# Products with w2 in an adaptive layer + FFN kernel: float32 on four column tiles in place of split float32r

## The chip, the cores and the metric

The kernel runs on one core of a Trainium2 chip. A core has TensorE for matrix products (in the profile PE, and PEld for its weight loads), VectorE (DVE), ScalarE (ACT), GpSimd (POOL) and SyncE (SP), which only issues transfers here. The metric is the device time of the whole program in microseconds (us), as the median of several runs.

## The reference

Shapes: x is 8 x 1024 x 512, cond 8 x 512, w1 512 x 512, w2 512 x 8192, base and the FFN weight 512 x 512, all float32.

```python
ae = layernorm(cond) * ln_g + ln_b
h = gelu(ae @ w1 + b1)                       # 8 x 512
xw = h @ w2 + b2                             # 8 x 8192: two sides of 512 x rank 8
x_a, x_b = split(xw, 2), each reshaped to (8, 512, 8)
layer = base[None] + einsum('bdr,bkr->bdk', x_a, x_b)
y = x + einsum('btc,bco->bto', x, layer)
# FFN: y and its weight scaled to float8_e4m3fn by their largest magnitudes, multiplied,
# unscaled, bias added, rounded to bfloat16
out = x + ffn(y)
```

The `x +` of y is done by adding one to the diagonal of base; the last line's x is loaded a second time at the end.

## The kernel before

Features lie on the 128 partitions, in KC = 4 groups of 128. There are two large stages. First the 8 batches are multiplied by their own layer (x_layer, L903: per batch 2 halves x 4 output chunks x 4 feature groups x 3 products of float32r parts, 96 matmuls), and the results stay in the buffer y (16 MB). Then, after the largest magnitude of all of y is known, the FFN runs over the 8 batches and the output is stored.

Ahead of both stands the stage that the change is about, the making of the low-rank factors:

- cond is normalised by DVE into ae (L535 to L540). PE transposes it with ident (L831), which POOL prepares, and DVE applies ln_g and ln_b into ae_t (L546). PE multiplies by w1 (L838, 16 float32 matmuls, two records each), ACT applies Gelu into h_t (L381).
- w2 (16 MB) comes in 16 slices of 1 MB, one for each side and rank (`SLICES`), each with 8 KB in a row for each partition. The slices land in the room of y, at most four in flight (L246 to L254, SP).
- To multiply in float32r without loss, a slice is split: ACT copies it rounded into part_hi (L374), DVE subtracts into part_lo (L552), both in halves of 128x1024, with two pairs of buffers in turn. ACT waits for w2_used, PE's count of halves done, before it writes a pair again (L373).
- h is split too and spread into h_spread (L562, L563) so that rank r falls into rows r, r+8, ...: PE makes for each half slice four matmuls 128x512 (L867) into one PSUM bank for each side. Two slices of 16 (`WHOLE` = 5 and 12) aren't split but multiplied as float32 with h_whole (L859). b2 is added by a matmul (L876).
- When a side is complete, ACT copies the bank into products (L387), PE spreads its rows with spread_rows into two stacks (finish_factors, L846), ACT copies them to a_stack and b_stack (L439, L448), and DVE puts the low part in place (L581).
- PE then forms the first layer (L900), DVE adds base (L697), ACT and DVE split the layer into layer_hi and layer_lo (L451, L703), and batch 0 starts (L922). The first half of x[0] is split before that by ACT (L400) and DVE (L592).

SP's queue is one order: small inputs, w1, the w2 slices, half of x[0] (L257), and then, after 26 of the 32 halves are used (L259), base, the rest of x[0], x[1], and after all of w2 is used, the FFN weight (L274) and x[2] to x[7]. keep_clock (L882) puts matmuls into PE's queue whose result isn't used.

Of the kernel before, what the change touches and what calls it, by code (L numbers as in the profile page):

```python
# [17 lines left out]
WHOLE = [5, 12]  # L18
SPLIT = [n for n in range(SLICES) if n not in WHOLE]
A_DONE = 9  # L20
BR = B * RANK
# [13 lines left out]
def adaln_ffn(nc, x, cond, base, w1, b1, w2, b2, ln_g, ln_b, w, bias, out):  # L35
# [5 lines left out]
    with ctx:  # L41
# [17 lines left out]
        bias_col = sb("bias_col", [P, KC], f32)  # L59
        half_step = sb("half_step", [P, 1], f32)  # L60
# [14 lines left out]
        with early:  # L75


            h_spread = sb("h_spread", [P, KC, RANK, P], f32r, early)
            b2_sb = sb("b2_sb", [RANK, SIDES, D], f32, early)


            spread_b2 = sb("spread_b2", [RANK, B, RANK], f32, early)
            spread_rows = sb("spread_rows", [P, STACKS, P // QUAD, QUAD], f32, early)
            ae = sb("ae", [B, D], f32, early)
            bands = sb("bands", [P, P // QUAD, STACKS, PER_STACK], f32, early)

            h_whole = sb("h_whole", [P, KC, len(WHOLE), BR], f32, early)
# [4 lines left out]
            h_t = sb("h_t", [P, KC, B], f32, early)  # L92
            h_hi = sb("h_hi", [P, KC, B], f32r, early)
# [33 lines left out]
        ps_t, ps_h = ps[:, 0, :], ps[:, 1, :]  # L127
# [11 lines left out]
        w2_in = [sem(f"w2_in{n}") for n in range(4)]  # L139
# [10 lines left out]
        ae_moved = sem("ae_moved")  # L150
# [3 lines left out]
        spread_ready = sem("spread_ready")  # L154
        w2_hi = sem("w2_hi")
        w2_lo = sem("w2_lo")
# [17 lines left out]
        x_hi = sem("x_hi")  # L174
        x_lo = sem("x_lo")
# [32 lines left out]
        def w2_slice(n):  # L208

            return y[:, n // 2, 2 * (n % 2):2 * (n % 2) + 2, :].rearrange("p a (k n) -> p (a k) n", n=N)  # L210
# [4 lines left out]

        def w2_half(n, j):

            return w2_slice(n)[:, 2 * j:2 * j + 2, :]
# [20 lines left out]
        def _(sp):  # L239
# [33 lines left out]
            sp.wait_ge(w2_used, 2 * SLICES)  # L273
# [43 lines left out]
        def _(pool):  # L317
# [4 lines left out]
            pool.memset(spread_b2[:, :, :], 0.0).then_inc(spread_steps, 1)  # L322
# [15 lines left out]
            pool.affine_select(out=spread_b2[:, :, :], in_=spread_b2[:, :, :], compare_op=ALU.not_equal, fill=1.0,  # L338
                               base=0, pattern=[[0, B], [-1, RANK]], channel_multiplier=1)\
                .then_inc(spread_steps, 1)  # L340

            for part in range(2):
                pool.wait_ge(spread_steps, 3 + part)
                pool.affine_select(out=spread_rows[:, :, :, :], in_=spread_rows[:, :, :, :],
                                   compare_op=ALU.not_equal, fill=1.0, base=-BR * part,
                                   pattern=[[-QUAD, STACKS], [0, P // QUAD], [-1, QUAD]], channel_multiplier=1)\
                    .then_inc(spread_steps, 1)
# [13 lines left out]
        def _(act):  # L361
# [4 lines left out]
            def split_w2(i):  # L366

                n = SPLIT[i]
                act.wait_ge(w2_in[n % 4], 16 * (n // 4 + 1))
                for j in range(2):  # L370
                    if i >= 2:

                        act.wait_ge(w2_used, 2 * SPLIT[i - 2] + j + 1)  # L373
                    act.activation(part_hi[i % 2][:, 2 * j:2 * j + 2, :], w2_half(n, j), ACT.Copy).then_inc(w2_hi, 1)  # L374

            for i in range(2):
                split_w2(i)
            for m in range(KC):

                act.wait_ge(h_sum, KC)  # L380
                act.activation(h_t[:, m, :], ps_h[:, B * m:B * (m + 1)], ACT.Gelu,  # L381
                               bias=b1_col[:, m:m + 1]).then_inc(h_ready, 1)

            def keep_product(s):

                act.wait_ge(w2_used, 2 * RANK * (s + 1))
                act.activation(products[:, s, :], ps[:, PRODUCT_BANK + s, :], ACT.Copy).then_inc(product_kept, 1)  # L387

            def split_x(b, h, par):
                if isinstance(b, int) and b == 0:  # L390

                    act.wait_ge(w2_used, 2 * (SLICES - 1 + h))
                else:

                    act.wait_ge(y_mm, 4 * b + 2 * h - 2)
# [35 lines left out]

            for i in range(2, A_DONE):
                split_w2(i)
            keep_product(0)
            for i in range(A_DONE, A_DONE + 2):
                split_w2(i)
# [4 lines left out]
            for i in range(A_DONE + 2, len(SPLIT)):  # L441
                split_w2(i)
# [594 lines left out]
```

## Time and profile before

| | |
|---|---|
| median of 3 runs | 340.57 us (340.56 to 340.85) |
| span of the profiled execution | 339.5 us |
| PE busy | 299.8 us, 88% |
| DVE busy | 234.8 us, 69% |
| ACT busy | 180.8 us, 53% |
| bytes moved by DMA | 68.35 MB, mean 201 GB/s |
| first w2 matmul (L867) starts | 28.54 us |
| first matmul of batch 0 (L922) starts | 76.44 us |

The profiled execution is one run; its span goes from the first to the last instruction, and about 1.1 us of the measured time lie around it. Busy shares are means over stages with different limits, so a stage is read from its own stretch. Records of float32 matmuls come in pairs: one matmul of the program is two records on PE and two on PEld.

### The profile page before, as it was taken

The page shows a single profiled execution, that of the slowest core. Times are in us where ns is not written, and L with a number is a line of the kernel's source. Part 1 is how long each engine was busy: PE and PEld are TensorE (multiplying, and loading weights), DVE is VectorE, ACT ScalarE, POOL GpSimd, SP SyncE. Part 2 cuts the span into 40 slices and gives each one's busy share as a digit, 9 for nine tenths or more (in the row PEclk, how much of TensorE's full clock was granted, in tenths as well). Part 3 has the DMA queues.
Part 4 walks back from the last instruction along what each step waited for, and adds up shares of the span by engine and source line. Part 5 has one row for each costly group of instructions (what it writes and reads, how often), then busy time and mean ns, then how long its engine had stood idle before and what let it go on. Part 6 is the DMA issues. An engine that isn't in the chain of part 4 may idle for free.

```text
span 339.5 us, 3584 instructions
## 1 busy us (share of the span) xinstructions
PE 299.8 (88%) x1292; PEld 214.4 (63%) x1292; DVE 234.8 (69%) x251; ACT 180.8 (53%) x159; POOL 11.0 (3%) x23
## 2 busy tenths in 40 slices
PE   0186999989999999999999999999997969779792
PEld 0185655558888888888888888888884424324331
DVE  1055869888678672972765739727624999999995
ACT  1603857554355544253435433534303999979993
POOL 1600000040000000000000000000000000000000
PEclk9999999999999999999999999999998999979999
DMA  7999980399994200000000000000883299999669
GB/s 222 427 422 427 419 318 0 102 421 429 431 425 170 127 0 2 0 0 0 0 0 0 0 0 0 0 0 0 306 313 125 72 358 396 409 421 413 259 280 360
DMA packets 12042, 68.35 MB, mean 201 GB/s; under 512 B 1776, under 2 KB 1776, under 8 KB 6912
## 3 DMA queue, kind: packets, MB, share of 16 engines
q1 hardware_dynamic: 12032, 68.22, 50.6%
q8 instruction: 6, 0.10, 0.1%
q14 instruction: 4, 0.03, 0.0%
HBM read 51.44 MB, written 16.78 MB: 201 GB/s over the span
## 4 chain that ended last, share of the span: by engine, by line
PE 72%; DVE 13%; issue 8%; ACT 4%; POOL 2%; DVEq 0%; POOLq 0%; ACTq 0%
PE ps L922 51%; PE ps L867 9%; DVE y L768 2%; PE ps L900 2%; PE ps L859 2%; PE ps L959 2%; PE ps L838 2%; DVE y_q L746 2%; DVE y_q L759 2%; ACT scaled L478 1%; DVE resid_a L768 1%; ACT y L469 1%; POOL h_spread L327 1%; DVE resid_b L768 1%; DVE y_q L754 1%
## 5 line engine op out<-in xcount | busy, mean ns | idle before, releaser
L922 PE MATMUL ps<-part_hi,layer_hi 128*128 128x512 f32 x256 | 99.8, 390 | 0.0
L922 PE MATMUL ps<-part_lo,layer_hi 128*128 128x512 f32 x256 | 99.7, 390 | 0.0
L922 PE MATMUL ps<-part_hi,layer_lo 128*128 128x512 f32 x256 | 99.7, 389 | 0.0
L959 PE MATMUL ps<-y_q,w_q 128*128 128x512 bf16 x256 | 58.3, 388 | 10.5 <-DVE y_q L759 6.1
L631 DVE TENSOR_REDUCE tile_max<-y (+1 forms) x28 | 34.0, 1215 | 38.7 <-ACT y L410 38.7
L922 PEld LDWEIGHTS ps<-part_hi,layer_lo 128*128 128x128 f32 x256 | 48.1, 188 | 10.1
L922 PEld LDWEIGHTS ps<-part_hi,layer_hi 128*128 128x128 f32 x256 | 48.1, 188 | 10.1 <-issue 0.4
L922 PEld LDWEIGHTS ps<-part_lo,layer_hi 128*128 128x128 f32 x256 | 48.1, 188 | 9.7
L959 PEld LDWEIGHTS ps<-y_q,w_q 128*128 128x128 bf16 x256 | 24.8, 99 | 44.0 <-ACT scaled L478 7.9
L400 ACT ACTIVATE part_hi<-y 128x2048 fp32r (+1 forms) x16 | 30.6, 1915 | 31.6 <-PE ps L922 30.9
L418 ACT ACTIVATE layer_hi<-layer_sum 128x1024 fp32r<-128x1024 f32 x15 | 15.9, 1062 | 50.9 <-PE ps L922 49.0
L478 ACT ACTIVATE scaled<-ps,bias_col,sc 128x1024 bf16<-128x1024 f32 x32 | 37.0, 1213 | 3.5 <-PE ps L959 3.4
L374 ACT ACTIVATE part_hi<-y 128x1024 fp32r<-128x1024 f32 x28 | 27.8, 1052 | 20.7 <-PE ps L867 14.1
L592 DVE TENSOR_TENSOR part_lo<-y,part_hi 128x2048 fp32r<-128x2048 f32 x16 | 36.8, 2302 | 2.2 <-ACT part_hi L400 1.7
L552 DVE TENSOR_TENSOR part_lo<-y,part_hi 128x1024 fp32r<-128x1024 f32 x28 | 32.7, 1221 | 7.6 <-ACT part_hi L374 7.6
L410 ACT ACTIVATE y<-ps 128x1024 f32 (+1 forms) x28 | 28.3, 1012 | 9.8 <-PE ps L922 9.8
L609 DVE TENSOR_TENSOR layer_lo<-layer_sum,layer_hi 128x1024 fp32r<-128x1024 f32 x15 | 18.3, 1223 | 15.0 <-ACT layer_hi L418 15.0
L469 ACT ACTIVATE y<-y,sc (+1 forms) x14 | 27.9, 2013 | 0.0
L867 PE MATMUL ps<-part_hi,h_spread 128*128 128x512 f32 x56 | 25.1, 448 | 2.9 <-DVE h_whole L566 2.9
L867 PE MATMUL ps<-part_lo,h_spread 128*128 128x512 f32 x56 | 23.6, 422 | 0.0
L768 DVE TENSOR_TENSOR y<-y,scaled 128x1024 f32<-128x1024 f32 x20 | 23.2, 1220 | 0.5 <-ACT scaled L478 0.5
L867 PEld LDWEIGHTS ps<-part_hi,h_spread 128*128 128x128 f32 x56 | 11.6, 207 | 10.2 <-DVE part_lo L552 4.2
(98 smaller groups left out, 204.7 us busy)
## 6 DMA issues: line engine op xcount, KB each, us to landing
y<-in_w SPq DMA_DIRECT2D x18, 1024.0 KB, 9.9
y<-in_x SPq DMA_DIRECT2D x7, 2048.0 KB, 9.7
y<-in_x SPq DMA_DIRECT2D x10, 1024.0 KB, 9.6
out<-y SPq DMA_DIRECT2D x20, 512.0 KB, 3.4
resid_a<-in_x SPq DMA_DIRECT2D x3, 1024.0 KB, 7.2
out<-resid_a SPq DMA_DIRECT2D x6, 512.0 KB, 7.3
resid_b<-in_x SPq DMA_DIRECT2D x2, 1024.0 KB, 6.7
out<-resid_b SPq DMA_DIRECT2D x4, 512.0 KB, 8.4
```

The lines of the kernel that those rows point to most:

```text
L374: act.activation(part_hi[i % 2][:, 2 * j:2 * j + 2, :], w2_half(n, j), ACT.Copy).then_inc(w2_hi, 1)
L400: act.activation(part_hi[h][:, :, :], y[:, b, :, N * h:N * (h + 1)], ACT.Copy).then_inc(x_hi, 1)
L410: act.activation(y[:, b, 2 * g:2 * g + 2, N * h:N * (h + 1)], ps[:, bank:bank + 2, :], ACT.Copy).then_inc(y_kept, 1)
L469: act.activation(y[:, t - 1, 2 * h:2 * h + 2, :], y[:, t - 1, 2 * h:2 * h + 2, :], ACT.Copy, scale=y_scale).then_inc(y_scaled, 1)
L478: act.activation(ffn[j], ps[:, 2 * j:2 * j + 2, :].rearrange("p a n -> p (a n)"), ACT.Identity, bias=bias_col[:, j:j + 1], scale=unscale). ...
L552: dve.tensor_tensor(part_lo[i % 2][:, 2 * j:2 * j + 2, :], w2_half(SPLIT[i], j), part_hi[i % 2][:, 2 * j:2 * j + 2, :].bitcast(f32), ALU.s ...
L592: dve.tensor_tensor(part_lo[h][:, :, :], y[:, b, :, N * h:N * (h + 1)], part_hi[h][:, :, :].bitcast(f32), ALU.subtract).then_inc(x_lo, 1)
L631: dve.tensor_reduce(tile_max[:, at:at + 1] if isinstance(b, int) else tile_max[:, bass.ds(at, 1)], src, AX.XY, ALU.max, apply_absolute_val ...
L768: dve.tensor_tensor(at, at, ffn[j], ALU.add).then_inc(added, 1)
L867: last = pe.matmul(ps[:, PRODUCT_BANK + side, :], h_spread[:, k, r, :], part[i % 2][:, k, :], start=(r == 0 and k == 0 and part is part_hi ...
L922: last = pe.matmul(ps[:, first_bank + c, :], w_part, x_part[h][:, k, :], start=(k == 0 and w_part is w_hi and x_part is part_hi), stop=(k ...
L959: last = pe.matmul(ps[:, 2 * j + h, :], w_q[:, k, P * j:P * (j + 1)], y_q[par][:, k, N * h:N * (h + 1)], start=(k == 0), stop=(k == KC - 1))
```

## The change

w2 is no longer split. Its float32 values go straight into float32 matmuls whose stationary operand is h with 32 columns. Four such matmuls, for four slices, write four different groups of 32 partitions of one PSUM bank ("column tiles"): rows 32g to 32g+7 or 32g+8 to 32g+15. h_pad holds h with 8 zero columns ahead and 24 behind; a window of 32 columns of it puts h at columns 0 to 7 or 8 to 15, and the two groups of slices of one side are summed in the same bank. This gives 4 groups x 4 feature groups = 16 chunks of 4 matmuls.

A chunk is 1 MB: one feature group of four slices, each partition getting four rows of 2 KB. Eight are in flight instead of four. base is loaded ahead of the last four chunks, which wait for h_ready, and all of x[0] right behind the chunks. spread_b2 and spread_rows get the new row order, by 6 instead of 3 selects on POOL. ae is transposed by four DVE transposes instead of PE. 14 unused bf16 matmuls on zeros stand at PE's start, four behind every chunk but the last and two behind that. The split of x[0]'s first half moves behind the copies of the products, in halves, between the copies of the two stacks of b.

```diff
-WHOLE = [5, 12]
-SPLIT = [n for n in range(SLICES) if n not in WHOLE]
-A_DONE = 9
-BR = B * RANK
+TILES = 4
+GROUPS = SLICES // TILES
+CHUNKS = GROUPS * KC
+W2_FLIGHT = 8
...
+        clock_zeros = w_q[:, 0, :]
...
-            h_spread = sb("h_spread", [P, KC, RANK, P], f32r, early)
+            h_pad = sb("h_pad", [P, KC, B + QUAD], f32, early)
...
+        def w2_chunk(group, k):
+
+            room = y[:, 2 * group:2 * group + 2, :, :].rearrange("p b c t -> p (b c t)")
+            return room.rearrange("p (g k n) -> p g k n", g=TILES, k=KC)[:, :, k, :]
...
-            for n in range(4):
-                sp.dma_start(w2_slice(n), w2[n]).then_inc(w2_in[n], 16)
-            for n in range(4, SLICES):
-
-                sp.wait_ge(w2_in[n % 4], 16 * (n // 4))
-                if n == SLICES - 2:
-
-                    sp.wait_ge(spread_ready, 1)
-                sp.dma_start(w2_slice(n), w2[n]).then_inc(w2_in[n % 4], 16)
-
-            sp.wait_ge(w2_used, 4)
+            def load_w2(i):
+                group, k = i // KC, i % KC
+                if i >= W2_FLIGHT:
+
+                    sp.wait_ge(w2_in[i % W2_FLIGHT], 16 * (i // W2_FLIGHT))
+                sp.dma_start(w2_chunk(group, k),
+                             w2[TILES * group:TILES * (group + 1), :, k, :].rearrange("g p n -> p g n"))\
+                    .then_inc(w2_in[i % W2_FLIGHT], 16)
+
+            for i in range(CHUNKS - KC):
+                load_w2(i)
+            sp.dma_start(base_sb[:, :, :], base).then_inc(base_in, 16)
+
+            sp.wait_ge(h_ready, KC)
+            for i in range(CHUNKS - KC, CHUNKS):
+                load_w2(i)
+
+            sp.wait_ge(w2_used, KC)
             sp.dma_start(y[:, 0, :, 0:N], x[0, :, :, 0:N]).then_inc(x_in[0], 16)
-
-            sp.wait_ge(w2_used, 2 * WHOLE[-1] + 2)
-            sp.dma_start(base_sb[:, :, :], base).then_inc(base_in, 16)
             sp.dma_start(y[:, 0, :, N:T], x[0, :, :, N:T]).then_inc(x0_in, 16)
...
             def load_x(b, par, before):
 
-                sp.wait_ge(w2_used, 4 * b + 4)
+                sp.wait_ge(w2_used, KC * (b // 2 + 1))
...
-            pool.memset(h_spread[:, :, :, :].bitcast(f32), 0.0).then_inc(spread_zero, 1)
-            pool.memset(h_whole[:, :, :, :], 0.0).then_inc(spread_zero, 1)
...
@@ scalar @@
-            for i in range(2):
-                split_w2(i)
+            act.wait_ge(h_sum, KC)
+            act.wait_ge(spread_zero, 1)
             for m in range(KC):
-
-                act.wait_ge(h_sum, KC)
-                act.activation(h_t[:, m, :], ps_h[:, B * m:B * (m + 1)], ACT.Gelu,
+                act.activation(h_pad[:, m, B:2 * B], ps_h[:, B * m:B * (m + 1)], ACT.Gelu,
                                bias=b1_col[:, m:m + 1]).then_inc(h_ready, 1)
...
-            for i in range(A_DONE + 2, len(SPLIT)):
-                split_w2(i)
-            split_x(0, 0, 0)
             keep_product(1)
-            for s in range(STACKS):
+
+            def keep_b(s):
 
                 act.wait_ge(factor_mm, STACKS + s + 1)
                 act.activation(b_stack[:, s, :], ps[:, FACTOR_BANK[1] + s, :], ACT.Copy).then_inc(stack_hi, 1)
+
+            keep_b(0)
+            act.wait_ge(x_in[0], 16)
+            for half in range(2):
+                act.activation(part_hi[0][:, 2 * half:2 * half + 2, :], y[:, 0, 2 * half:2 * half + 2, 0:N],
+                               ACT.Copy).then_inc((x0_hi, x_hi)[half], 1)
+            keep_b(1)
...
@@ vector @@
+            dve.memset(clock_zeros, 0.0).then_inc(zeros_ready, 1)
+            dve.memset(h_pad[:, :, :], 0.0).then_inc(spread_zero, 1)
+            then(dve.memset(ae[:, :], 0.0))
...
+            for q in range(TILES):
+                dve.transpose(ae_turned[QUAD * q:QUAD * (q + 1), :, :],
+                              ae[:, :].rearrange("p (k q n) -> p k q n", k=KC, q=TILES)[:, :, q, :])\
+                    .then_inc(ae_turns, 1)
...
+            low_b(0)
+            split_x0(0, x0_hi)
             dve.wait_ge(base_ready, 1)
 
             dve.wait_ge(layer_mm, 1)
...
+            split_x0(1, x_hi).then_inc(x_lo, 1)
             for m, (hi, lo) in enumerate(((first_hi_ready, first_lo_ready), (layer_hi_ready, layer_lo_ready))):
...
+            low_b(1)
             sum_layer(0, 4, (1,))
...
@@ tensor @@
+            pe.wait_ge(zeros_ready, 1)
+            keep_clock_early(14)
...
-            pe.wait_ge(spread_ready, 1)
-            for n in range(SLICES):
...
+            pe.wait_ge(h_ready, KC)
+            for group in range(GROUPS):
+                side, q = group // 2, group % 2
+                for k in range(KC):
+                    i = KC * group + k
+                    pe.wait_ge(w2_in[i % W2_FLIGHT], 16 * (i // W2_FLIGHT + 1))
+                    for g in range(TILES):
+
+                        last = pe.matmul(ps[QUAD * g:QUAD * (g + 1), PRODUCT_BANK + side, :],
+                                         h_pad[:, k, B * (1 - q):B * (1 - q) + QUAD], w2_chunk(group, k)[:, g, :],
+                                         start=(q == 0 and k == 0), stop=(q == 1 and k == KC - 1),
+                                         skip_group_check=True)
                     last.then_inc(w2_used, 1)
-                if r == 1:
...
+                    if group == 2 and k == 0:
+                        finish_factors(0)
+                    if q == 0 and k == KC - 1:
+
+                        pe.wait_ge(b2_in, 16)
+                        pe.wait_ge(spread_steps, 8)
+                        pe.matmul(ps[:, PRODUCT_BANK + side, :], spread_b2[:, :, :, :].rearrange("p g q b -> p (g q b)"),
+                                  b2_sb[:, side, :], start=False, stop=False, skip_group_check=True)
+                    if i < CHUNKS - 1:
+                        keep_clock_early(4)
+            keep_clock_early(2)
             finish_factors(1)
```

## Rows read from the trace of the kernel before

**Rows 1.** The page: busy tenths of PE and GB/s in 40 slices.

```profile
PE   0186999989999999999999999999997969779792
GB/s 222 427 422 427 419 318 0 102 421 429 431 425 170 127 0 2 0 0 0 0 0 0 0 0 0 0 0 0 306 313 125 72 358 396 409 421 413 259 280 360
```

**Rows 2.** Busy time by stretch: us, each engine (x instructions), PEclk, DMA share, GB/s.

```profile
47.00:48.00 1.00, 1.00 (x6) 0.80 (x5) 0.00 (x0) 0.94 (x1) 0.00 (x0) 1.00 1.04 383
48.00:49.00 1.00, 1.00 (x6) 0.84 (x5) 0.85 (x1) 1.00 (x3) 0.00 (x0) 1.00 1.00 369
...
50.00:55.00 5.00, 5.00 (x18) 2.41 (x16) 5.00 (x6) 5.00 (x7) 0.00 (x0) 1.00 0.01 4
```

**Rows 3.** Waits from 0 to 75 us: who waited for whom, total, times, longest.

```profile
PE ps L831 <- POOL bands L334: 15.7, 1, 15.7
...
ACT part_hi L374 <- PE ps L867: 14.1, 7, 4.3
...
PEld ps L867 <- DVE part_lo L552: 4.2, 11, 0.8
```

**Rows 4.** The chain from 0 to 75 us in order: start, us, what.

```profile
17.70 0.88 DVE ae_t L546 x4
...
18.72 6.98 PE ps L838 x32
...
28.54 6.79 PE ps L867 x16
...
42.26 3.58 PE ps L859 x8
...
64.20 5.95 PE ps L867 x24
...
72.61 0.71 DVE b_stack L581
```

**Rows 5.** Timeline from w2's end to batch 0.

```profile
70.17 0.60 ACT L387 ACTIVATE layer_sum<-ps 128x512 f32<-128x512 f32 x1 [0.16 <-PE ps L867]
...
70.82 1.99 PE L846 MATMUL ps<-layer_sum,spread_rows 128*128 128x512 f32 x4 [0.69 <-ACT layer_sum L387]
71.98 0.60 ACT L448 ACTIVATE b_stack<-ps 128x512 fp32r<-128x512 f32 x1 [1.22 <-PE ps L846]
...
73.36 1.21 PE L900 MATMUL ps<-b_stack,a_own 128*128 128x256 f32 x8 [0.56 <-DVE b_stack L581]
...
75.59 1.29 DVE L703 TENSOR_TENSOR layer_lo<-layer_sum,layer_hi 128x512 fp32r<-128x512 f32 x2
...
76.44 0.47 PE L922 MATMUL ps<-part_hi,layer_hi 128*128 128x512 f32 x1
```

**Rows 6.** The chain from 70 us on, one batch of x_layer (seven alike).

```profile
88.52 21.79 PE ps L922 x96
```

**Rows 7.** Timeline at the start: start, us, engine, line, operation.

```profile
3.98 0.53 DVE L540 TENSOR_SCALAR ae<-y,ln_mv,ln_s 8x512 f32<-8x512 f32 x1
```

**Rows 8.** Line L244, the small loads: issue time of the last, time to landing.

```profile
L244 SPq DMA_DIRECT2D bias_col<-in_bias x1: 432/432/432, 3.1 to 3.1; - x1
...
DMA to landing us min/median/max: 4.0/4.2/4.5
```

**Rows 9.** Line L254, w2 slices 4 to 15: first and last issue, time to landing.

```profile
L254 SPq DMA_DIRECT2D y<-in_w x12: 327/328/328, 9.9 to 37.3; - x12
...
DMA to landing us min/median/max: 9.9/9.9/11.3
```

**Rows 10.** The page's costliest groups: ACT's and DVE's halves of a split.

```profile
L374 ACT ACTIVATE part_hi<-y 128x1024 fp32r<-128x1024 f32 x28 | 27.8, 1052 | 20.7 <-PE ps L867 14.1
...
L552 DVE TENSOR_TENSOR part_lo<-y,part_hi 128x1024 fp32r<-128x1024 f32 x28 | 32.7, 1221 | 7.6 <-ACT part_hi L374 7.6
```

**Rows 11.** Busy time by stretch, late in the kernel, with PEclk in the third-last column.

```profile
296.00:300.00 4.00, 1.96 (x10) 0.69 (x7) 4.00 (x7) 4.00 (x4) 0.00 (x0) 1.00 0.99 403
...
302.00:304.00 2.00, 2.00 (x7) 0.63 (x5) 2.00 (x3) 0.98 (x1) 0.00 (x0) 0.50 1.04 438
```

More of the change, by code:

```diff
@@ L138, in adaln_ffn @@
         w_in = sem("w_in")
-        w2_in = [sem(f"w2_in{n}") for n in range(4)]
+        w2_in = [sem(f"w2_in{n}") for n in range(W2_FLIGHT)]
         x_in = [sem(f"x_in{n}") for n in range(2)]
@@ L149, in adaln_ffn @@
         ae_ready = sem("ae_ready")
[L150 removed]
+        ae_turns = sem("ae_turns")
+        zeros_ready = sem("zeros_ready")
         ae_t_ready = sem("ae_t_ready")
@@ L337, in _ @@
             pool.wait_ge(spread_steps, 2)
[L338 to L347, printed above, removed]
+            for q in range(2):
+                at = spread_b2[:, :, q, :]
+                if q:
+                    pool.wait_ge(spread_steps, 3)
+                pool.affine_select(out=at, in_=at, compare_op=ALU.not_equal, fill=1.0, base=-TILES * q,
+                                   pattern=[[-1, TILES], [0, B]], channel_multiplier=1).then_inc(spread_steps, 1)
+            for stack in range(STACKS):
+                for q in range(2):
+                    at = spread_rows[:, stack, :, :].rearrange("p a (b q g) -> p a b q g", q=2, g=TILES)[:, :, :, q, :]
+                    pool.wait_ge(spread_steps, 4 + 2 * stack + q)
+                    pool.affine_select(out=at, in_=at, compare_op=ALU.not_equal, fill=1.0,
+                                       base=-(PER_STACK * stack + B * q),
+                                       pattern=[[0, P // QUAD], [-1, PER_STACK], [-QUAD, TILES]],
+                                       channel_multiplier=1).then_inc(spread_steps, 1)
             pool.wait_ge(base_in, 16)
@@ L670, in batch @@
                     max_y(b, 1, g)
-            split_w2(1, 1)
-            for i in range(2, A_DONE + 2):
-                for j in range(2):
-                    split_w2(i, j)
             dve.wait_ge(stack_hi, 1)
@@ L682, in _, with low_b, split_x0 @@
             own_rows(0)
-            for i in range(A_DONE + 2, len(SPLIT)):
-                for j in range(2):
-                    split_w2(i, j)
-            split_x(0, 0)
-            for s in range(STACKS):
+            def low_b(s):
                 dve.wait_ge(stack_hi, 1 + s + 1)
                 stack_low(b_stack, s, FACTOR_BANK[1] + s, 2 * QUAD, 2 * QUAD).then_inc(stack_lo, 1)
+            def split_x0(half, hi):
+                dve.wait_ge(hi, 1)
+                return dve.tensor_tensor(part_lo[0][:, 2 * half:2 * half + 2, :], y[:, 0, 2 * half:2 * half + 2, 0:N],
+                                         part_hi[0][:, 2 * half:2 * half + 2, :].bitcast(f32), ALU.subtract)
+            low_b(0)
+            split_x0(0, x0_hi)
             dve.wait_ge(base_ready, 1)
@@ L826, in _, with keep_clock, keep_clock_early @@
         def _(pe):
-            pe.wait_ge(consts, 6)
-            pe.wait_ge(ae_ready, 1)
-            for k in range(KC):
-                pe.matmul(ps_t[:, B * k:B * (k + 1)], ae[:, P * k:P * (k + 1)], ident[0:B, 0:B],
-                          start=True, stop=True).then_inc(ae_moved, 1)
+            def keep_clock(count, bank, stationary, moving):
+                for _ in range(count):
+                    pe.matmul(ps[:, bank, :], stationary, moving, start=True, stop=True)
+            def keep_clock_early(count):
+                keep_clock(count, 0, clock_zeros[:, 0:P], clock_zeros)
+            pe.wait_ge(zeros_ready, 1)
+            keep_clock_early(14)
             pe.wait_ge(w1_in, 16)
@@ L880, in _ @@
+            keep_clock_early(2)
             finish_factors(1)
-            def keep_clock(count, bank, stationary, moving):
-                for _ in range(count):
-                    pe.matmul(ps[:, bank, :], stationary, moving, start=True, stop=True)
             def layer(b, first_bank):
@@ L906, in x_layer @@
                 for g in range(2):
+                    if isinstance(b, int) and b == 0 and h == 0 and g == 1:
+                        pe.wait_ge(stack_lo, STACKS)
                     if h == 0 and not (isinstance(b, int) and b == 0 and g == 0):
```

87 lines of the change are left out of this document (12 added, 75 removed).

## The prediction

> **What bounds the kernel now.** I read the page's slices first [rows 1]. PE is at nine tenths nearly everywhere, but the GB/s row is near 420 from slice 2 to 5 and then falls to zero for two slices while PE works on. So the stage that multiplies by w2 isn't held by its transfers any more. The stretches say it finely [rows 2]: the last transfers run at 48 us, and from 50 to 55 us only 4 GB/s move while PE, DVE and ACT are all busy. The waits [rows 3] show the ring that sets this pace: ACT waits 14.1 us for PE to free a part buffer, and PE waits for DVE's low part. Ahead of it, PE's transposes wait 15.7 us for POOL's constants. The chain in order [rows 4] gives the places: w1's product from 18.72 us, the first w2 matmul at 28.54, the last w2 matmul's end at 64.20 + 5.95 = 70.15 us. Then come the copies to the stacks, the first layer, and batch 0 at 76.44 us [rows 5]. From there on PE is the bound, one batch of 96 matmuls taking 21.79 us, 0.227 us each [rows 6]. I find nothing in that part, nor in the FFN, that the change touches, so the whole of it should shift rigidly. The question is at which time batch 0 starts.
>
> **Start, up to h.** The transposes leave PE and no longer wait for ident. ae is ready at 3.98 + 0.53 = 4.5 us [rows 7]. No DVE transpose stands in the trace. Each moves 128 elements in a row on 32 partitions; the nearest row is 512 elements on 64 partitions at 0.71 us [rows 4], so four cost between nothing and 2.8 us. Either way they are hidden: ln_g and ln_b, which the next step needs, land with the fourth small load at 3.1 + 4.5 = 7.6 us at the latest [rows 8]. Then 0.88 us for ae_t [rows 4] gives 8.5 us. The 14 unused matmuls ahead of it on PE take at most 14 x 0.424 = 5.9 us at the slow pace (the first 16 w2 matmuls, 6.79 us, 0.424 each [rows 4], against 0.227 later: the 1.2 and the 2.4 GHz level). They end by about 7 us and delay nothing. w1's product took 6.98 us [rows 4] at the slow level, and half of that if the unused matmuls have raised the clock: 12.0 to 15.5 us. From its end to the first w2 matmul lay 28.54 - 25.70 = 2.84 us [rows 4]; DVE's spreading of h leaves it, Gelu stays, so 0.8 to 2.8 us. h is ready between 12.8 and 18.3 us; I take 15.
>
> **DMA.** Before, w2's last slice landed at 37.3 + 9.9 = 47.2 us, and slices were issued, one for each landing, every (37.3 - 9.9) / 11 = 2.49 us [rows 9]. base now stands ahead of the last four chunks: + 2.49 us. The rest is the price of rows of 2 KB in place of 8 KB. One bound is nothing: 49.7 us. The other comes from the half of x[0], which has 2 KB rows and ran at 383 and 369 GB/s from 47 to 49 us [rows 2], 2.79 us for 1 MB: + 16 x 0.30 = 4.8 us, 54.5 us. That load was the last in the queue, and its run-out is in those figures, so I take a bit less, 2.7 us: + 3.2, the last chunk lands at 52.9 us. The Trainium skill ("DMA: Bandwidth & Descriptors", Specifications) asks for 512 B only for line rate, by which the change of rows would be free and the time 3.2 us lower than my sum; the two stretches of x[0] say it isn't quite. Each issue costs SP 0.33 us [rows 9]; twice that would still fit in 2.49. The last four chunks wait for h, and SP reaches them only when chunk 3 has landed, near 18 to 20 us, so this wait costs nothing while h is there by 18 us.
>
> **PE in the w2 stage.** It had 56 x 4 float32r records; ACT's and DVE's splits of 14 slices, 28 x 1.05 and 28 x 1.22 us [rows 10], go altogether. New are 64 float32 matmuls, two records each. An unsplit float32 record with 64 columns costs 3.58 / 8 = 0.447 us [rows 4]. No row shows matmuls on separate column tiles side by side. One bound is full overlap: four tiles in the time of one, 2 x 0.447 = 0.89 us for a chunk. The other is none: 8 x 0.447 = 3.58. I take full overlap, because the four write disjoint partitions with disjoint columns, but this is the step with the least evidence. The four clock matmuls are bf16 at about 0.227 each [rows 6]: 0.91. A chunk is 1.80 us, 16 are 28.8, b2's two matmuls 2.0 and finish_factors(0) 1.99 (four records [rows 5]): 32.8 us. From 15 us PE would be through at 47.8, from 18.3 at 51.1, both before the last chunk can be (52.9 + 0.9). So the **transfers set the end**, with 3 to 6 us of reserve on PE; at the slow level for the first 6.8 us PE would lose some 3.4 us of that. End of w2: 52.9 + 0.9 + 0.1 = 53.9 us.
>
> POOL's selects, six where there were three: b2's matmul comes behind chunk 3, at 20 us or later. POOL was through its bands at 15.7 us [rows 3] with h_spread's memset still in it, so six at even 0.71 us fit.
>
> **From the end of w2 to batch 0.** Before: 76.44 - 70.15 = 6.29 us. Up to the layer matmuls nothing changes: 73.36 - 70.15 = 3.21 us [rows 5]. x[0]'s first half lands 2.7 us behind the last chunk, 1.6 us behind w2's end; ACT wants it at 71.98 + 0.60 - 70.15 = 2.4. Its split, before beside the last w2 matmuls, now stands on the path: DVE does half one (1.22 us [rows 10]) behind the low part at 3.3 until 4.75, the two sums 1.29 (as the pair at L703 [rows 5]) until 6.0, half two until 7.3, and the first low part of the layer 0.65 until 7.9. Batch 0 starts 7.95 us behind w2's end, 1.66 more than before. Its columns 256 on are needed 24 x 0.227 = 5.4 us later; DVE and ACT need 0.65 + 0.71 + 1.22 + 1.05 + 1.22 = 4.85, so nothing waits, with 0.6 us to spare. The FFN weight is loaded behind w2, both halves of x[0] and x[1], 5 MB x 2.5 to 2.7 = 13 us after 52.9, at 66 us; DVE reaches it some 6.7 us into batch 0, at 68.6. Should it be late, DVE is held with the maxima of batch 0 and the split for batch 1 behind it, which PE wants only 10 us later.
>
> **Sum.** Batch 0 starts at 53.9 + 7.95 = 61.9 instead of 76.44 us: - 14.5. The profiled span 339.5 becomes 325.0; with the 1.1 us around it, 326.0 against the median 340.57.
>
> **Rivals.**
> 1. Forecast, transfers set the end: 326.0. With free 2 KB rows 322.8, and 321 if the tail stays at 6.3 us; with x[0]'s pace 327.6, and to 330 with h late and the clock slow at first.
> 2. Tiles overlap by half (their streams share a way in): a chunk 4 x 0.447 + 0.91 = 2.70, 43.2 + 4.0 from 15 us is 62.2, batch 0 at 70.2: 334.3, to 337 with h late. For it: nothing shows four float32 streams at once.
> 3. **The slower side: records in strict order.** A float32 matmul is two records on the same tile, and the second must wait for the first. If the next tile's first record can't pass it, tile g + 1 overlaps only with the second record of tile g: a chunk is 5 x 0.447 + 0.91 = 3.15 us, 50.4 + 4.0 from 15 is 69.4, batch 0 at 77.4: 341.5, and 345 with h at 18.3. It decides from (76.44 - 7.95 - 15 - 4.0) / 16 = 3.1 us a chunk on; then the 15 x 0.91 us of clock matmuls, which are hidden in my forecast, are on the path. The Trainium skill ("TensorE: Matmul & The Clock Gate", Part 3) states both that tiles overlap with 4 ns between their starts and that matmuls start and end strictly in program order; the first gives my forecast, the second, with paired records, gives this rival. No row here tells which holds.
> 4. No overlap: a chunk 4.49 us, 71.8 + 4.0 + 15 = 90.8, batch 0 at 98.8: 363.
> 5. The clock stays at the lower level in the stage, because each chunk is waited for: in the FFN it fell to 0.50 after a stretch in which PE was busy 1.96 of 4 us [rows 11]. A chunk 3.6 us, others double, from 18.3: w2 ends at 84, 357. Against it: here PE would be busy 1.8 of 2.7 us.
>
> **Chances.** Forecast 0.66, rival 2 0.12, rival 3 0.12, rivals 4 and 5 0.05 each. Faster than before by over 0.2% (0.7 us, about what a measurement of this kernel can tell from no change): the first two and a small part of the third, 0.79; within, 0.02; slower 0.19. The range 320.5 to 341 takes in the first two and the lower part of the third.
>
> **What would show it.** Right: PE starts of four tiles within a few ns, L867's successor waiting for DMA between chunks, chunks landing 2.5 to 2.8 us apart, last near 53 us, batch 0 near 62, batches of 21.8 us. Wrong: PE without a gap between chunks and ahead of no DMA wait (rivals 2 to 4), a pitch of the first x_layer matmuls near 0.43 us (rival 5), a wait of PE inside batch 0 or 1 for DVE (weight or second layer half), or DVE's transposes ending after 7.6 us.

## The result, and the profile after

The changed kernel takes 329.0 us (median, 328.18 to 329.07) against 340.71 us before: ratio 0.9643, 95% interval 0.9621 to 0.9665. The forecast was 326.0, range 320.5 to 341.

| | before | predicted | after |
|---|---|---|---|
| first w2 matmul | 28.54 | 15 | 14.70 |
| last w2 data landed | 48.6 (read as 47.2) | 52.9 | 54.4 |
| end of the w2 stage | 70.15 | 53.9 | 55.5 |
| batch 0 starts | 76.44 | 61.9 | 63.33 |
| from there to the span's end | 263.06 | 263.1 | 263.97 |
| span | 339.5 | 325.0 | 327.3 |

So 13.1 us went before batch 0, and 0.9 us came back behind it. The w2 stage itself is hardly shorter: 40.8 us from its first matmul to its end, against 41.6 before. It starts 13.8 us earlier. The page of after has the same two rows as [rows 1]; PE is busy from the first slice on, and GB/s stays near 390 up to slice 6 instead of reaching 420 and then dropping to zero while PE works.

```profile
PE   7899978799999999999999999999987698887793
GB/s 203 393 387 386 398 387 387 435 426 426 408 187 78 0 1 0 0 0 0 0 0 0 0 0 0 0 0 117 372 153 128 198 401 401 389 422 409 239 298 322
```

The waits of PE from 0 to 75 us. The wait for POOL and the ring of part buffers [rows 3] are gone. In their place PE waits for DMA, as was forecast, though only ahead of the last four chunks.

```profile
PEld ps L836 <- DMA y<-in_w: 5.5, 4, 2.0
...
PE ps L836 <- DMA y<-in_w: 3.5, 4, 1.5
...
PE ps L891 <- DVE layer_lo L673: 1.5, 1, 1.5
```

The timeline of after: start, us, engine, line, operation (L836 the tiled w2 matmuls, L803 the unused clock matmuls, L532 the transposes, L815 w1's product).

```profile
4.59 1.30 DVE L532 STREAM_TRANSPOSE ae_turned<-ae 32x128 f32<-32x128 f32 x4
...
8.31 5.55 PE L815 MATMUL ps<-ae_t,y 128*128 128x8 f32 x32 [1.32 <-DVE ae_t L538]
...
14.70 1.94 PE L836 MATMUL ps<-y,h_pad 128*32 128x512 f32 x8 [0.83 <-ACT h_pad L369]
...
23.14 0.64 PE L836 MATMUL ps<-y,h_pad 128*32 128x512 f32 x4
...
23.14 1.06 PE L836 MATMUL ps<-y,h_pad 128*32 128x512 f32 x8
...
23.59 0.61 PE L836 MATMUL ps<-y,h_pad 128*32 128x512 f32 x4
...
51.73 1.06 PE L836 MATMUL ps<-y,h_pad 128*32 128x512 f32 x8 [0.68 <-DMA y<-in_w]
...
54.41 1.07 PE L836 MATMUL ps<-y,h_pad 128*32 128x512 f32 x8 [0.64 <-DMA y<-in_w]
...
63.33 0.47 PE L891 MATMUL ps<-part_hi,layer_hi 128*128 128x512 f32 x1 [1.55 <-DVE layer_lo L673]
```

A chunk of eight records takes 1.06 us, where two single records of 0.447 us were costed at 0.89. The three rows from 23.14 to 23.59 are one chunk, first half, whole and second half: four records start within a tenth of a us and run 0.6 us each, and the other four start from 23.59 on. So four records run side by side, then the other four. The profile doesn't say which record belongs to which tile; that the first four are the first records of the four tiles is the likely reading. The last two chunks start 2.68 us apart, each behind a wait for DMA.

### The profile page after: what moved, and what is told of

Same layout as the page of the kernel before. It is cut to its first block, busy times and chain, and to the rows that moved or that the text cites. A ratio compares the mean times of both kernels' runs of the same rounds, so it can differ in the third digit from the quotient of the medians.

```text
span 327.3 us, 3645 instructions
## 1 busy us (share of the span) xinstructions
PE 298.9 (91%) x1360; PEld 196.8 (60%) x1360; DVE 202.8 (62%) x212; ACT 153.6 (47%) x132; POOL 5.8 (2%) x24
## 4 chain that ended last, share of the span: by engine, by line
PE 64%; SPq 11%; DVE 9%; issue 5%; DMA 5%; ACT 4%; ACTq 0%; DVEq 0%
PE ps L891 53%; SPq L245 10%; PE ps L927 8%; DMA y<-in_w 5%; ACT scaled L464 2%; PE ps L866 2%; DVE y L739 2%; DVE y_q L717 1%; DVE y_q L730 1%; ACT y L455 1%; DVE y_q L771 1%; SPq L251 1%; DVE resid_a L739 1%; DVE y_q L725 1%; DVE part_lo L656 1%
## 5 line engine op out<-in xcount | busy, mean ns | idle before, releaser
L927 PE MATMUL ps<-y_q,w_q 128*128 128x512 bf16 x256 | 60.0, 395 | 11.6 <-DVE y_q L730 6.2
L891 PEld LDWEIGHTS ps<-part_hi,layer_hi 128*128 128x128 f32 x256 | 48.1, 188 | 11.7 <-DVE part_lo L656 1.9
L385 ACT ACTIVATE part_hi<-y 128x2048 fp32r (+1 forms) x15 | 28.7, 1915 | 30.9 <-PE ps L891 30.9
L564 DVE TENSOR_TENSOR part_lo<-y,part_hi 128x2048 fp32r<-128x2048 f32 x15 | 34.3, 2287 | 1.0 <-ACT part_hi L385 0.6
L581 DVE TENSOR_TENSOR layer_lo<-layer_sum,layer_hi 128x1024 fp32r<-128x1024 f32 x15 | 18.3, 1222 | 15.0 <-ACT layer_hi L403 15.0
L803 PE MATMUL ps<-w_q 128*128 128x512 bf16 x88 | 25.5, 427 | 2.0 <-DVE w_q L520 1.2
L803 PEld LDWEIGHTS ps<-w_q 128*128 128x128 bf16 x88 | 8.0, 107 | 25.0 <-issue 19.2
L836 PE MATMUL ps<-y,h_pad 128*32 128x512 f32 x128 | 18.7, 660 | 4.3 <-DMA y<-in_w 3.5
L553 DVE TENSOR_TENSOR a_stack<-ps,a_stack 32x1024 fp32r<-32x1024 f32 x2 | 2.4, 1224 | 26.4 <-ACT a_stack L420 26.4
L375 ACT ACTIVATE layer_sum<-ps 128x512 f32<-128x512 f32 x2 | 1.2, 597 | 36.0 <-PE ps L836 36.0
```

The source lines that it names most:

```text
L385: act.activation(part_hi[h][:, :, :], y[:, b, :, N * h:N * (h + 1)], ACT.Copy).then_inc(x_hi, 1)
L564: dve.tensor_tensor(part_lo[h][:, :, :], y[:, b, :, N * h:N * (h + 1)], part_hi[h][:, :, :].bitcast(f32), ALU.subtract).then_inc(x_lo, 1)
L803: pe.matmul(ps[:, bank, :], stationary, moving, start=True, stop=True)
L836: last = pe.matmul(ps[QUAD * g:QUAD * (g + 1), PRODUCT_BANK + side, :], h_pad[:, k, B * (1 - q):B * (1 - q) + QUAD], w2_chunk(group, k)[:, ...
L891: last = pe.matmul(ps[:, first_bank + c, :], w_part, x_part[h][:, k, :], start=(k == 0 and w_part is w_hi and x_part is part_hi), stop=(k ...
L927: last = pe.matmul(ps[:, 2 * j + h, :], w_q[:, k, P * j:P * (j + 1)], y_q[par][:, k, N * h:N * (h + 1)], start=(k == 0), stop=(k == KC - 1))
```

## Experiments

Two theories of the whole are told apart. One is the prediction's: the split ring was the bound and float32 tiles remove it, so that transfers set the end. The other came up on looking at the times: h is there 14 us earlier, and that by itself might carry the gain. The kernel before was run beside each experiment and took 340.80 to 340.95 us; the ratios are against these runs. Spans and starts are those of one profiled execution each, and executions of one kernel often differ by about 1 us (those of the changed kernel had spans of 326.4, 327.2, 327.3 and 327.3).

### One part alone: DVE's transposes in the kernel before

```diff
+            for q in range(4):
+                dve.transpose(ae_turned[QUAD * q:QUAD * (q + 1), :, :],
+                              ae[:, :].rearrange("p (k q n) -> p k q n", k=KC, q=4)[:, :, q, :])\
+                    .then_inc(ae_moved, 1)
...
-            pe.wait_ge(consts, 6)
-            pe.wait_ge(ae_ready, 1)
-            for k in range(KC):
-                pe.matmul(ps_t[:, B * k:B * (k + 1)], ae[:, P * k:P * (k + 1)], ident[0:B, 0:B],
-                          start=True, stop=True).then_inc(ae_moved, 1)
```

> The kernel BEFORE with one part of the change alone: ae transposed by DVE in place of PE with POOL's ident; w2 still split. Theory of the ring (from 28.5 to 70.15 us the w2 stage was bound by ACT, DVE and PE and not by transfers): h and its spreading are there at about 18 in place of 28.5, the ring's 41.6 us start that much earlier, batch 0 near 66, span 329, so most of the gain would be had without float32 tiles. Rival (the ring is held by something else once it starts early: slices still landing until 47 us, or the clock at its lower level for longer): the w2 stage grows longer than 41.6 us and the span is 333 or more; if the start gives nothing, 339.

Measured: 331.88 us, ratio 0.9723 (0.9685 to 0.9760), span 330.0. In its chain the first w2 matmul is at 18.87, the ring's end at 60.33, batch 0 at 66.60:

```profile
18.87 6.62 PE ps L866 x16
...
54.36 5.95 PE ps L866 x24
...
60.33 0.60 ACT layer_sum L388
...
66.60 8.41 PE ps L921 x36
```

The ring is as long as before (41.44 us against 41.61) and starts 9.67 us earlier. Nine of the change's 11.7 us can be had by this part alone.

### The same part undone in the changed kernel

```diff
-            for q in range(TILES):
-                dve.transpose(ae_turned[...], ...)
...
+            pe.wait_ge(consts, 6)
+            pe.wait_ge(ae_ready, 1)
+            for k in range(KC):
+                pe.matmul(ps[:, 0, B * k:B * (k + 1)], ae[0:B, P * k:P * (k + 1)], ident[0:B, 0:B],
+                          start=True, stop=True).then_inc(ae_turns, 1)
```

> The changed kernel with one part undone: ae is transposed by PE again, for which it waits for POOL's ident and bands (ready at 11.5 us here, since h_spread's memset is gone). h comes 6 us later, near 20.5 us. Theory (h and the transfers are two bounds of the same stage, 1 to 3 us apart): PE needs 37 us from there, w2 ends at 57.5 in place of 55.5, batch 0 at 65.5, span 329.3 to 330. So the DVE transposes, worth 9 us when added alone to the kernel before, are worth only 2 within the change. Rival (the transposes carry the gain in the changed kernel too): span 335 or more. Rival (fully hidden): 327.3.

Measured: 332.45 us, ratio 0.9733 (0.9662 to 0.9804), span 330.9, batch 0 at 66.90. The first w2 matmul came at 22.32, 7.6 us later than in the changed kernel (I had expected 6: w1's product took 6.96 us here, all at the slow level, after 4.4 us of waiting for POOL). Of these 7.6 us only 3.6 arrived at batch 0. PE then had no wait for a chunk left, so it set the end. The reserve of PE was 4.0 us, within the 3 to 6 of the forecast. Both runs say the same: the early start is worth 9 us where the engines are the bound, 3.5 where the transfers take over. The transposes without the rest of the change give 9.1 us, the rest without the transposes 8.4 (its interval allows 6.7 to 11.5). Together they give 11.7 and not 17, so nearly 6 us are a gain that either of them gives alone.

Even here the w2 stage starts 6.2 us earlier than in the kernel before (22.32 against 28.54): POOL is ready at 11.5 us in place of 15.7, since h_spread's memset is gone, and DVE no longer spreads h. The stage then takes 36.8 us (to 59.1) in place of 41.6, and the tail 7.8 in place of 6.3. So of the 9.5 us at batch 0, 6.2 are again an earlier start, 4.8 are what float32 on tiles saves with PE as the bound, and 1.5 go back in the tail.

### No column tiles

```diff
-                        last = pe.matmul(ps[QUAD * g:QUAD * (g + 1), PRODUCT_BANK + side, :],
-                                         h_pad[:, k, B * (1 - q):B * (1 - q) + QUAD], w2_chunk(group, k)[:, g, :],
+                        at = 120 - QUAD * g - B * q
+                        last = pe.matmul(ps[:, PRODUCT_BANK + side, :],
+                                         h_pad[:, k, at:at + P], w2_chunk(group, k)[:, g, :],
```

> The changed kernel with one edit: no column tiles. h stands at columns 32g + 8q of 128 columns of zeros, and all four float32 matmuls of a chunk use the whole array. Theory (the overlap of four tiles carries the change): eight records cost 8 x 0.43 = 3.4 us a chunk instead of 1.0, with the clock matmuls 4.4; 16 of them and 4 us from 14.7 end at 89, batch 0 near 97, span about 361, slower than the kernel before by 6%. Rival (the transfers hide PE anyway, tiles are not needed): span within 3 us of 327.

Measured: 361.67 us, ratio 1.0595 (1.0550 to 1.0639), span 363.9 in the profiled run, batch 0 at 99.18. Chain, one chunk and its clock matmuls of 16:

```profile
28.03 3.43 PE ps L837 x8
31.46 0.86 PE ps L803 x4
```

Unsplit float32 without tiles would have made the kernel slower by 6%. The overlap brings a chunk's pitch from 3.43 to 0.99 us, 3.5-fold. This was the step with the least evidence ahead of the result, and it holds. The profiled execution was the longest of the five; the others had spans of 359.0 to 360.9 us.

### Rows of 8 KB for w2

```diff
-            room = y[:, 2 * group:2 * group + 2, :, :].rearrange("p b c t -> p (b c t)")
-            return room.rearrange("p (g k n) -> p g k n", g=TILES, k=KC)[:, :, k, :]
+            n = KC * group + k
+            return y[:, n // 2, 2 * (n % 2):2 * (n % 2) + 2, :].rearrange("p a (g n) -> p (a g) n", n=N)
...
-        "w2": ....reshape(SLICES, P, KC, D),
+        "w2": ....reshape(GROUPS, TILES, P, KC, D).transpose(0, 3, 2, 1, 4).reshape(CHUNKS, P, TILES, D),
```

> The changed kernel with one edit: the host lays w2 out chunk by chunk and a chunk lands in one piece of y, so each partition gets one row of 8 KB in place of four of 2 KB. Theory (transfers set the end of the w2 stage, and rows of 2 KB cost rate): chunks land 2.5 us apart in place of 2.7, the last near 50 us in place of 54.4, GB/s back at 420 from 387, SP's issues 0.33 us each. PE, which without waits would be through its last chunk at about 52, then sets the end: batch 0 near 60 in place of 63.3, span 324 in place of 327.3. Rival (the rate fell because eight chunks are in flight, or by TensorE's reads): rate stays near 387, span stays 327.

Measured: 325.57 us, ratio 0.9527 (0.9488 to 0.9567), span 324.3, batch 0 at 59.62. By stretch from 20 to 30 us, first the changed kernel, then this one; the last column is GB/s:

```profile
20.00:30.00 10.00, 10.00 (x58) 2.46 (x54) 0.00 (x0) 0.00 (x0) 0.00 (x0) 1.00 1.05 387
```

```profile
20.00:30.00 10.00, 10.00 (x58) 2.49 (x54) 0.00 (x0) 0.00 (x0) 0.00 (x0) 0.99 1.02 423
```

Rows of 2 KB in place of 8 KB cost 36 GB/s, and batch 0 starts 3.7 us later for them. Eight chunks are in flight in both kernels, so their number isn't the cause. PE and the transfers are level now: from its first chunk to its last but one PE waited for none, and it reached the last, started at 50.69 us, within 0.1 us of its landing.

### Four chunks in flight

```diff
-W2_FLIGHT = 8
+W2_FLIGHT = 4
```

> The changed kernel with four chunks in flight in place of eight. SP took 2.58 us (median) for each issue of a chunk of 2 KB rows, about the time a chunk takes to land, so the queue itself was full and the limit of eight was hardly what held it. Theory: four are enough, chunks still land 2.7 us apart, span within 0.7 of 327.3. Rival (the deeper queue carries the rate): landings farther apart, span 330 or more.

Measured: 329.24 us, ratio 0.9653 (0.9625 to 0.9682), span 327.5. SP's issues, changed kernel and this one (durations in ns), and time to landing:

```profile
L245 SPq DMA_DIRECT2D y<-in_w x16: 392/2584/4300, 3.9 to 38.6; - x16
...
DMA to landing us min/median/max: 6.4/15.1/16.5
```

```profile
L245 SPq DMA_DIRECT2D y<-in_w x16: 367/368/1816, 3.9 to 41.2; - x16
...
DMA to landing us min/median/max: 6.7/11.6/13.3
```

The deeper queue brings nothing; with it SP only stands longer in its own issues. It is the number of rows queued that goes with this: eight chunks with rows of 8 KB, in the run above, had issues of 0.33 us (median).

### x[0]'s first half ahead of the last chunks, base behind

```diff
-            sp.dma_start(base_sb[:, :, :], base).then_inc(base_in, 16)
+            sp.wait_ge(w2_used, KC)
+            sp.dma_start(y[:, 0, :, 0:N], x[0, :, :, 0:N]).then_inc(x_in[0], 16)
...
-            last.then_inc(base_ready, 1)
+                                   ident[:, :], ALU.add).then_inc(base_ready, 1)
...
+                dve.wait_ge(base_ready, m + 1)
```

> The changed kernel with the order of two loads changed: the first half of x[0] comes ahead of the last four chunks and is split while ACT and DVE are idle, base comes behind the chunks, and DVE waits for POOL's addition to base column group by column group. Theory (the split of x[0] on the way costs 1.66 us): from w2's end to batch 0 6.3 us in place of 7.9, batch 0 near 61.9 in place of 63.3 and the chunks a tenth of a us later (a row of 2 KB ahead instead of 8), span 325.8. Rival: base with POOL's four additions (3.8 us in all before) is late now and holds DVE, no gain or worse, 327 to 329.

Measured: 328.13 us, ratio 0.9600 (0.9557 to 0.9642), span 326.6, batch 0 at 61.93, where w2's end was 55.7: 6.25 us in place of 7.8. The extra price of x[0]'s split on the way was as forecast. Against the changed kernel the time differs by 0.9 us, with ranges that overlap (326.95 to 328.63 and 328.18 to 329.07); it is the place of batch 0, 1.4 us earlier, that shows it. The span fell by 0.7 us only, where 1.5 was expected: the part behind batch 0's start took 264.7 us here, and so it did with rows of 8 KB, against 264.0 in the changed kernel.

### Rows of 8 KB and the new load order together, with four and with two clock matmuls

The first kernel has both edits above and nothing else.

> The changed kernel with both edits that were tried alone: rows of 8 KB for w2, and x[0]'s first half loaded and split ahead of the last four chunks with base behind them. If the two act on different terms (PE is through w2 at 51.7 us, and 6.25 us lie from there to batch 0), batch 0 starts near 58.0 us in place of 63.3 and the span is about 322 to 322.7, the time near 324. If they share a term (base behind the chunks now lands while PE is already past its sums, or PE's own 1.97 us a chunk hides the earlier landings), batch 0 is at 59 or later.

Measured with four: 324.02 us, ratio 0.9498 (0.9469 to 0.9526), span 323.0, batch 0 at 58.34, 5.0 us earlier than in the changed kernel, where the two alone gave 3.7 and 1.4. They add up.

The second kernel differs from it by this line:

```diff
-                        keep_clock_early(4)
+                        keep_clock_early(2)
```

> As the kernel with both edits, and two clock matmuls behind each chunk in place of four. Since with rows of 8 KB PE had no wait for a chunk from 14.6 to 51.7 us, it is PE that ends the stage there, and 15 x 2 x 0.22 = 6.5 us of unused matmuls are more than the 2 us by which it lags. The transfers should set the end again, last chunk near 50.0, end of w2 near 51.1, batch 0 0.6 us earlier than with four. Rival: with PE busy 1.45 of 2.5 us a chunk the clock falls to its lower level; then the steps up to batch 0 and its first matmuls are slower, 2 to 4 us more.

Measured with two: 324.17 us, ratio 0.9507 (0.9490 to 0.9525), span 323.0, batch 0 at 58.34 again. PE had 4.0 us of waits for chunks now, but the last chunk landed no earlier, so my 0.6 us don't exist: with four, PE was at the last chunk just as it landed. In the stretch from 40 to 50 us, which holds PE's wait of 2.5 us for a chunk, the granted clock was 0.66, and chunks took 1.94 us while it was low:

```profile
40.00:50.00 10.00, 7.47 (x32) 0.98 (x30) 2.36 (x2) 2.01 (x2) 0.00 (x0) 0.66 1.01 422
```

By 50 us it was back, and nothing of it arrived at batch 0. Two in place of four bring neither harm nor gain here.

### No clock matmuls between the chunks

```diff
-                    if i < CHUNKS - 1:
-                        keep_clock_early(4)
```

> The changed kernel without the four unused matmuls behind each chunk (the 14 at the start and the two at the end stay). Theory (they keep the clock up, and being hidden behind the transfers they cost nothing): PE is busy 1.0 of 2.7 us a chunk, the granted clock falls to 0.50 by the end of the stage; a chunk at 2.0 us is still hidden, but finish_factors, the first layer and batch 0's first matmuls run at half speed: batch 0 1 to 2 us later, its first 5 us cost 2.5 more, span 330 to 332. Rival (the clock stays up without them): 327.3, or lower by 0.3 since nothing stands ahead of a chunk.

Measured: 331.29 us, ratio 0.9710 (0.9687 to 0.9733), span 329.6, batch 0 at 65.55. From 50 to 56 us the granted clock was 0.50, the 1.2 GHz level, after PE had been busy 5.51 us of the ten before:

```profile
50.00:56.00 6.00, 4.45 (x24) 0.40 (x16) 0.00 (x0) 0.00 (x0) 0.00 (x0) 0.50 1.05 387
```

```profile
54.80 1.93 PE ps L836 x8
56.73 0.97 PE ps L803 x2
57.70 1.84 PE ps L823 x2
```

The last chunk takes 1.93 us instead of 1.11, the two clock matmuls hold PE after ACT's copy, and the first finish_factors matmul takes 1.84 instead of 1.14. That, with a chunk landing 0.4 us later and a copy that ends before PE is free, is the 2.2 us. From 60 us on the granted clock was 1.00, so batch 0 wasn't slow, and the 2.5 us expected there did not come: the span of 329.6 lies just under the 330 to 332 expected.

### No clock matmuls at the start

```diff
-            keep_clock_early(14)
```

> The changed kernel without the 14 unused matmuls at the start. They raised the clock, if at all, only within w1's product (5.55 us in place of 6.98 before). Theory (PE has 2 to 3 us of reserve in the w2 stage, the transfers set its end): h comes 1.5 us later, at 16.1, the first chunks run slow a little longer, and nothing of it arrives at the end of w2: last chunk at 54.4, span 327.3 within 0.5. Rival (the reserve is used up: PE first waited for a chunk as late as 46.3 us): the end of w2 moves by 1 to 3 us.

Measured: 328.78 us, ratio 0.9645 (0.9627 to 0.9662), span 327.5, batch 0 at 63.52. h came 1.8 us later (16.48 in place of 14.70) and was absorbed. The 14 are worth nothing here.

Nor do the 14 always bring these 1.8 us. In the ten kernels of this document that have the 14 and the DVE transposes, the 14 took 4.93 to 6.10 us and w1's product behind them 6.97 to 5.07, the one long where the other was short, by and large: 4.93 and 6.97 without clock matmuls between the chunks, 5.75 and 5.55 in the changed kernel, 6.10 and 5.07 with all three edits. What PE gained in the one it mostly lost in the other. In each of the ten the granted clock was 0.50 from 11 to 13 us, in the middle of the product.

### Clock matmuls in the FFN

```diff
             def second(t, par):
+                pe.wait_ge(ffn_ready, 4 * t - 3)
+                keep_clock(4, 0, w_q[:, 0, 0:P], w_q[:, 1, :])
                 pe.wait_ge(q_ready, KC * t + KC)
```

> The changed kernel with four unused matmuls ahead of each FFN batch, between the wait for the first PSUM bank and the wait for y_q. Theory (the part behind batch 0's start is 0.9 us longer than before, 263.97 against 263.06 us, because the clock falls to 0.5 at 262 to 266 us, a place where PE is late for ACT): the clock stays up, the stage is 0.5 to 1.5 us shorter, span 326 to 326.8. Rival (DVE and ACT set the FFN's pace and the clock's falls cost nothing): 327.3. Rival (the unused matmuls stand in the way): 328 or more.

Measured: 327.77 us (327.18 to 327.92, against 328.18 to 329.07 of the changed kernel), ratio 0.9598 (0.9529 to 0.9668), span 325.4, batch 0 at 62.91 and 262.5 us from there, 1.5 less than in the changed kernel. The profile is of the shortest execution of this kernel and of the longest of the other; the medians differ by 1.2. By stretch, changed kernel and this one; the third last column is the granted clock:

```profile
264.00:268.00 4.00, 4.00 (x16) 1.59 (x15) 4.00 (x6) 2.40 (x3) 0.00 (x0) 0.77 1.05 419
...
308.00:312.00 4.00, 4.00 (x15) 1.67 (x14) 3.89 (x6) 4.00 (x3) 0.00 (x0) 0.72 1.01 405
```

```profile
264.00:268.00 4.00, 4.00 (x20) 1.80 (x19) 4.00 (x7) 4.00 (x4) 0.00 (x0) 1.00 1.05 413
...
308.00:312.00 4.00, 3.95 (x19) 1.84 (x19) 3.79 (x6) 4.00 (x4) 0.00 (x0) 1.00 1.02 409
```

### All three edits

This is the kernel with rows of 8 KB and the new load order, and with the clock matmuls in the FFN.

> The changed kernel with the three edits that helped alone: rows of 8 KB for w2, x[0]'s half ahead of the last four chunks with base behind, and four unused matmuls ahead of each FFN batch. The first two gave batch 0 at 58.34 us and a span of 323.0 with 264.7 us behind batch 0's start; the third took that part to 262.5. If they add up: batch 0 at 58.3, span 320.9, time near 322.3, 5.4% below the kernel before. If the third gives only its own part of a clock fall that stands elsewhere here: 322 to 323 of span.

Measured: 322.95 us (322.79 to 324.11), ratio 0.9484 (0.9460 to 0.9508), span 321.1, batch 0 at 58.52 and 262.6 us from there. It beats the changed kernel by 6 us and the kernel before by 17.8. The last edit takes 1.9 us off the span of the two before it and 1.1 off the median. The smaller number is the safer one: the profile without it is of a long execution (spans 321.4, 321.6, 323.0 and 323.0), the one with it of a short one (321.1 or 321.2 four times, then 322.3 and 322.4).

## Why the prediction was right

**The mechanism held.** Transfers set the end of the w2 stage; four float32 tiles overlap; the split ring is gone; everything behind moves along. Rivals 2 to 4 fell with the eight records of 1.06 us, and the run without tiles shows rival 4's cost where the tiles don't overlap: 361.67 us where 363 was worked out. Rival 3 was carried by the rule of strict order and asked for 2.24 us for the eight records of a chunk (5 x 0.447); the pitch was 0.99, and four records start within a tenth of a us. The Trainium skill's other sentence ("TensorE: Matmul & The Clock Gate", Part 3), that tiles on different groups overlap, agrees with the trace (3.5-fold by the pitches). How its strict order applies to the two records of one matmul no run here shows, since the profile doesn't name a record's tile.

**The 3 us between 326.0 and 329.0** are three terms, of which one is a reading error.

- The start of batch 0: + 1.4, of which the last landing is + 1.5 and the tail - 0.1. I took the median of [rows 9], 9.9 us, for the last slice. It was the last slice that had the maximum there, 11.3 us: it landed at 48.6, not 47.2. (Half of x[0] was issued right behind it, which may be the reason.) That explains 1.4 us. The price of 2 KB rows came out right: 2.7 us a chunk was taken, and the last two starts stand 2.68 apart. That was partly luck. The two stretches from 47 to 49 us that it was read from held the last slice too, which had rows of 8 KB and landed at 48.6, and the step from their 2.79 down to 2.7 was a guess. The Trainium skill's 512 B ("DMA: Bandwidth & Descriptors", Specifications) as the mark for full rate doesn't agree with the trace: 387 GB/s with rows of 2 KB against 423 with rows of 8 KB.
- Behind batch 0: + 0.9. "Should shift rigidly" was the wrong step. Nothing there was edited, but the clock's falls moved: before, one stood at the FFN's start (0.57 from 260 to 264 us), where it cost nothing that shows; after, one stands at 262 to 266, in the middle of batch work. SP's transfers show the place: the first output at 14.62 us behind the end of x_layer in both kernels, the next two groups at 20.4 and 25.0 in both, the fourth at 29.64 before and 30.29 after; the last sixteen outputs take 25.89 us before and 26.72 after. The two runs with clock matmuls in the FFN have no fall in these places (one is left at the FFN's start) and come back to 29.6 and 25.83. With rows of 8 KB, without clock matmuls in the FFN, it is again 30.3 and 26.88. So the fall's cost is shown; why a fall starts at the one place or the other is not settled.
- The rest, 0.7 us, is a slip of bookkeeping. I took the 1.1 us between the median 340.57 and the span 339.5 for time outside the span, but the two are of different executions. Every execution whose span is on record, of any kernel here, took 1.7 to 1.9 us more than that span. So the median execution of the kernel before had a span near 338.9, and the profiled one was about 0.6 us longer. Counted from the medians, this 0.7 us belongs inside the span; no trace says where.

**Smaller steps.** The transposes took 1.30 us for four (0 to 2.8 forecast) and ended at 5.9 us, hidden behind the small loads at 7.3 us. h at 14.7 (12.8 to 18.3, taken 15). The tail 7.8 us (7.95). Clock matmuls between the chunks: hidden behind the transfers as costed, and worth 2.2 us. Rival 5 priced a low clock in the whole stage at 357 us with those matmuls in the queue; without them the granted clock was 0.50 to 0.87 from 20 to 40 us and again, after 1.00 from 40 to 45, from 45 to 56, and the kernel took 331.29, since a chunk of 1.93 us still fits between two landings. The 14 at the start neither harm nor help. SP's issues were mispriced without harm: 0.33 us each was taken, at most twice that, and they took 2.58 (median), so SP reached the last four chunks at 32 us and not at 18 to 20. The run with four in flight, with issues of 0.37 us and the same time, shows that nothing hung on it. The count of 56 x 4 float32r records for the w2 stage before should read 112 records; no sum used it. And the 0.424 us of the first matmuls, called the 1.2 GHz level, stand in stretches where the profile's row has a granted clock of 1.00 (25 to 35 us before, 1 to 7 us after). They are twice the later 0.227, as in stretches with 0.50, but the row doesn't show the low level there.

**Where a right total hid a gap.** The sum never asked what each part would give alone. In it, w2's float32 tiles looked like the gain and the transposes like a hidden detail of 0 us. The run with transposes alone shows 9 of 11.7 us. The sum's own rows had it: the ring of 41.6 us [rows 4] was waiting for h, which waited 15.7 us for POOL [rows 3].

## What to carry to other kernels

When a stage is bound by engines and starts late, look first at what it waits for at its start: here four small operations moved to an idle engine gave 9 us by themselves, the redesign of the stage 8.4 without them, and both together 11.7. Price each part of a change alone and against the others, since two edits that shorten the same stage share their gain. Once transfers are the bound, the row length, the load order and the last load's landing (not the median one) are the terms that count.

## What the runs showed of the hardware

- Four float32 matmuls 128x512 with 32 columns each, on four column tiles, have a pitch of 0.99 us in place of 3.43 for four on the whole array, both at a granted clock of 1.00.
- Loads with rows of 2 KB ran at 386 to 392 GB/s, the same bytes with rows of 8 KB at 414 to 425. With eight 1 MB loads of 2 KB rows in flight an issue on SP lasts 2.6 us, with four of them 0.37, with eight of 8 KB rows 0.33.
- Without clock matmuls between the chunks, PE ran one chunk (1.1 us at the high level, 1.9 at the low) and waited for the next, and the granted clock was 0.55 from 30 to 40 us and 0.50 from 50 to 56. With four bf16 matmuls (0.97 us together) behind each chunk it was 1.00 from 25 us to the end of the stage.
- 14 matmuls from 1.24 us on, ahead of w1's product, took 4.93 to 6.10 us, and the product 6.97 to 5.07, against 6.96 without them. With a wait of 4.4 us between, the product took 6.96.
